# One W2 group on the other side of the fourth group of layer 0's scores

## The chip, the cores and the metric

The kernel runs on one core of a Trainium2 chip. The metric is device time in microseconds of one execution, as the median of several runs. TensorE (PE in the rows) multiplies matrices, with its weight loads shown as an engine of their own (PEld); VectorE is DVE, ScalarE is ACT, GpSimd is POOL, and SyncE (SP) issues the DMAs.

## What is computed

Two layers, one after the other, over x of 4 batches x 1024 tokens x 256 features and a context of 64 keys for each batch, in 16 heads of 16 features:

```python
# layer 0: cross-attention, projection, residual, layer norm
score = einsum('bhqd,bhkd->bhqk', query, key) * scale     # then masked
attn  = softmax(score); ctx = einsum('bhqk,bhkd->bhqd', attn, value)
x     = layernorm(q + ctx @ Wo.T + bo) * gamma + beta
# layer 1: causal cross-attention, residual, layer norm, feed-forward
att_h = layernorm(att + q) * ln_g + ln_b
out   = gelu(att_h @ W1.T + b1) @ W2.T + b2 + att_h       # W1: 256 -> 1024, W2: 1024 -> 256
```

## The kernel before, in words

The 4096 tokens are cut into eight tiles of 512 tokens. A tile goes through four stages, and a step of the program works on four tiles at a time: `tx` is in layer 0's attention, `ty` in layer 1's attention, `tv` (one older) in layer 1's norm, W1 and GELU, and `to` (the oldest) in W2 and the output. `run_steps` runs the same step function on each engine: tiles 0 to 2 written out one by one, tiles 3 to 6 in a loop that does two steps in each turn, tile 7 and the drain written out again. An engine does its instructions in the order in which its own step function issues them; engines meet only at semaphores.

Products are made in three matmuls each, of high and low parts (`split3`, lines 468 to 470): W2 has eight groups of hidden features (`FG` = 8) and two halves of the output (m = 0 and 1), so a call of `w2(to, m, g0, g1, ...)` issues three matmuls for each group from g0 up to, but not including, g1. For m = 0 each group waits for GpSimd's low part of its hidden features; for m = 1 no group waits.

What stands around the change, in TensorE's step function (`step`, from line 810):

- the first half of W2 for `to`, with the variance statistic of `ty` in it, then the mean statistic of `tv`
- four sub-tiles of layer 0's plain scores (`scores_max`, line 585), which are there only to find the maximum of each query. Each of the two matmul banks of a sub-tile waits until VectorE has reduced that bank for the sub-tile before (`mx_ready`, line 596; the reduction is line 1232)
- W2 groups of the second half between the sub-tiles
- ahead of the fourth sub-tile, a variance statistic for `tv` (`statistic`, line 742), which waits for GpSimd's sum of squares (line 1466). That sum follows ScalarE's square (line 1042), which follows VectorE's centring (line 1284)
- `turn_max` (line 602): the maxima are transposed (four transposes, line 610) after the last reduction; ScalarE negates them (line 981)
- the attention proper (`attention`, line 668): stacked scores with the negated maxima added by a matmul (lines 630 and 634), exponentials on ScalarE (line 995), values (lines 646 and 649).

VectorE's order in the same stretch (line 1319 on): the reductions for sub-tile 0, the centring, the reductions for sub-tile 1, the normal of `ty` (line 1267), the reductions for sub-tile 2, the output addition for W2's first half (line 1249), the reductions for sub-tile 3, then the low part of the normal and the output addition for the second half.

Of the kernel before, what the change touches and what calls it, by code (L numbers as in the profile page):

```python
# [52 lines left out]
FG = FF // P  # L53
# [70 lines left out]
def wait(eng, sem, n):  # L124

    if not isinstance(n, int) or n > 0:
        eng.wait_ge(sem, n)
# [9 lines left out]
def build(nc, xT, ctxT, maskT, wqT0, wkT0, wvT0, woT0, wqT1, wkT1, wvT1, w1T, w2T, vecs, bvs, consts, outT):  # L137
    with ExitStack() as ctx:
# [182 lines left out]
        def w2_bank(ty):  # L321

            return psA if ty is None else psP
# [139 lines left out]
        def _(pe):  # L463
            def split3(out, w_hi, w_lo, a_hi, a_lo, start, stop):

                k_n = len(w_hi)
                for k in range(k_n):
                    pe.matmul(out, w_hi[k], a_hi[k], start=start and k == 0, stop=False)  # L468
                    pe.matmul(out, w_hi[k], a_lo[k], start=False, stop=False)  # L469
                    last = pe.matmul(out, w_lo[k], a_hi[k], start=False, stop=stop and k == k_n - 1)  # L470
                return last
# [12 lines left out]
            def hold_clock(out, n):  # L484

                for _ in range(n):
                    pe.matmul(out[:, 0:P], f(ones[:]), f(ones[:]), start=True, stop=True)
# [17 lines left out]
            def values_1(b):  # L505
                if b == 0:
                    pe.wait_ge(loaded["wv1"], 16)
                    pe.wait_ge(att_ready[0], 1)
                context_values(raw_wv1, b)
# [75 lines left out]
            def scores_max(l, t, i):  # L585

                if i == 0:
                    wait(pe, q_hi_ready[l], t.count(KC, KC))
                    if l == 0:
                        wait(pe, mask_ready, t.count(1, 1))  # L590
                tok = slice(i * P, (i + 1) * P)
                masked = l == 0 or (t.half == 0 and i == 0)
                nm = nm0 if l == 0 else nm1
                for c in range(KC):
                    if i > 0:
                        wait(pe, mx_ready[l], t.count(SUB * KC, KC * (i - 1) + c + 1))
                    last = pe.matmul(psS[:, c, :], q_hi[l][:, c, tok], kb_hi[l][:, c, :], start=True, stop=not masked)  # L597
                    if masked:
                        last = pe.matmul(psS[:, c, :], nm[:, tok], tile_id[:], start=False, stop=True)  # L599
                    last.then_inc(sn_ready[l], 1)  # L600
# [139 lines left out]
            def statistic(out, src, done):  # L740

                pe.matmul(out, f(ones[:]), src, start=True, stop=True).then_inc(done, 1)  # L742
# [15 lines left out]
            def w2(t, m, g0, g1, ty, tv):  # L758

                if m == 0 and g0 == 0:  # L760
                    pe.wait_ge(wl_ready, W_ORDER["w2"])
                    if ty is not None:
                        wait(pe, att_ready[1], tv.count(KC, 1))
                    elif tv is None:
                        wait(pe, out_ready, t.count(KC, 0))
                sl = slice(m * P, (m + 1) * P)
                for g in range(g0, g1):
                    if m == 0:
                        wait(pe, h_lo_ready, t.count(FG, g + 1))
                    last = split3(w2_bank(ty)[:, m, :], [w2_hi[:, g, sl]], [w2_lo[:, g, sl]], [h_hi[:, g, :]], [h_lo[:, g, :]],  # L770
                                  g == 0, g == FG - 1)
                if g1 == FG:
                    last.then_inc(w2_done, 1)
# [36 lines left out]
            def step(tn, tx, ty, tv, to):  # L810
                if tx is None:
                    drain_step(ty, tv, to)
                    return
                most, quarter = FG - 3, FG // SUB
                first, second, third = ty is None, ty is not None and tv is None, tv is not None and to is None
                if third:
                    wait(pe, pr_ready[1], tv.count(PAIRS, PAIRS))
                    hold_clock(psS[:, 0, :], 9)
                if to is not None:
                    w2(to, 0, 0, most, ty, tv)  # L820
                if ty is not None:
                    wait(pe, sqsum_ready[0], ty.count(1, 1))
                    if tv is not None:
                        wait(pe, refined[1], tv.count(2 * KC, 2 * KC - 1))
                    statistic(psF[:, 1, :], sqsum[:], var_ready[0])
                if to is not None:
                    w2(to, 0, most, FG, ty, tv)
                if tv is not None:
                    wait(pe, att_ready[1], tv.count(KC, KC))
                    wait(pe, zsum_ready, tv.count(1, 1))  # L830
                    statistic(psF[:, 0, :], zsum[:], mean_ready)
                if tx.half == 0:
                    wait(pe, kb_ready[0], KB * tx.batch() + KC)
                for i in range(SUB):
                    if i == SUB - 1 and tv is not None:
                        wait(pe, dev_step[0], ty.count(2, 1))
                        wait(pe, sqsum_ready[1], tv.count(1, 1))
                        statistic(psF[:, 1, :], zsum[:], var_ready[1])
                    scores_max(0, tx, i)
                    if third and i < SUB - 1:  # L840
                        wait(pe, q_lo_ready[0], tx.count(KC, KC))
                        hold_clock(psA[:, 0, :], 3)
                    if first and i == 0:
                        pe.wait_ge(loaded["wv0"], 16)
                        pe.wait_ge(ctx_doubled, 1)
                    if first and i < SUB - 1:
                        context_values(raw_wv0, i)
                    if to is not None and i < SUB - 1:
                        w2(to, 1, i * quarter, (i + 1) * quarter, ty, tv)
                if to is not None:  # L850
                    w2(to, 1, FG - quarter, FG - 1, ty, tv)
                if first:
                    pe.wait_ge(consts_ready, 2)
                turn_max(0, tx, tx, ty)
                if first:
                    context_values(raw_wv0, B - 1)
                if to is not None:
                    w2(to, 1, FG - 1, FG, ty, tv)
                attention(0, tx, tn, tx, ty, tv, to)
                if ty is not None and ty.half == 0:  # L860
                    wait(pe, kb_ready[1], KB * ty.batch() + KC)
                if tv is not None:
                    w1(tv, 0, tx, ty)
                    w1(tv, 1, tx, ty)
                for i in range(SUB):
                    if ty is not None:
                        scores_max(1, ty, i)
                    if tv is not None:
                        w1(tv, 2 + i, tx, ty)
                    if i == 0 and first:  # L870
                        keys(1, raw_wk1, psA, 1)
                        folds_0()
                    if second and i < SUB - 1:
                        folds_1(*((0, FG - 2), (FG - 2, FG - 1), (FG - 1, FG))[i])
                if ty is not None:
                    turn_max(1, ty, tx, ty)
                if tv is not None:
                    w1(tv, FG - 2, tx, ty)
                    w1(tv, FG - 1, tx, ty)
                if first:  # L880
                    hold_clock(psS[:, 1, :], 5)
                mean_x(tx, ty)
                if first:
                    for b in range(B // 2):
                        values_1(b)
                    for m in range(KC):
                        for k in range(KC):
                            out_proj_half(tx, m, k, ty)
                    for b in range(B // 2, B):
                        values_1(b)  # L890
                    pe.wait_ge(bias_ready, 3)
                if second:
                    pe.wait_ge(bias_ready, 4)
                    pe.wait_ge(max_rows_ready, 1)
                    pe.wait_ge(consts_ready, len(raw_const))
                if ty is not None:
                    attention(1, ty, tn, tx, ty, tv, to)
                if tn is not None:
                    if ty is None:
                        q0(tn, 0)  # L900
                        q0(tn, 1)
# [641 lines left out]
```

## Time and profile before

| | us |
|---|---|
| median of 3 runs | 525.04 (524.62 to 526.03) |
| profiled execution, its own time | 527.35 |
| span of the profiled execution | 525.3 |
| TensorE busy | 496.8 |
| VectorE, ScalarE, GpSimd busy | 331.2, 301.6, 203.8 |

In the rows below, times run from the start of the span. A row of a time line gives the start, the duration, the engine, the line of the kernel, the operation, what is written and what is read, with the shapes; brackets at the end give the idle time of that engine ahead of the instruction and the engine that ended it. Matmuls follow one another before the one ahead has ended (its end is modelled), so the distance between two starts is what a matmul costs in a row of them.

The five steps with both a new and an old tile are called steps 1 to 5 here (tiles 3 to 7 as `tx`). Their fourth sub-tiles of scores lie at 172.9, 229.5, 284.6, 341.2 and 396.4 us.

### The profile page before, as it was taken

What the parts mean: (1) busy time and instruction counts of PE and PEld (TensorE: products, weight loads), DVE (VectorE), ACT (ScalarE), POOL (GpSimd) and SP (SyncE); (2) the same over time, 40 slices, a digit from 0 to 9 for tenths busy, and PEclk for the clock granted to TensorE, in tenths of its full rate; (3) what the DMA queues carried; (4) which work ended last, traced back from release to release, by engine and by line L of the source; (5) the groups of instructions that cost most, each with busy time, mean ns of one, the idle gap of its engine ahead of it and who ended that gap; (6) DMA issues with size and microseconds to landing.
All of it is one profiled execution on the core that took longest, in us unless ns stands there. A gap on an engine that the chain in (4) does not pass through costs nothing.

```text
span 525.3 us, 7145 instructions
## 1 busy us (share of the span) xinstructions
PE 496.8 (95%) x2318; PEld 337.0 (64%) x2318; DVE 331.2 (63%) x461; ACT 301.6 (57%) x459; POOL 203.8 (39%) x160
## 2 busy tenths in 40 slices
PE   8799698978999999999999999999999999899997
PEld 7556356655767677675767686667676776426776
DVE  4648756486748773887568764977487748834211
ACT  2166251627883687448863887278836884347580
POOL 6207003630563337611843076505633351005462
PEclk9999895989999999999999999999999999959999
DMA  8952614060505350343116240615051500600011
GB/s 259 231 181 52 167 36 103 0 163 0 121 3 125 95 124 15 83 122 83 41 41 158 62 96 0 162 40 120 3 127 49 121 4 0 158 4 0 1 41 40
DMA packets 36511, 42.40 MB, mean 81 GB/s; under 512 B 15634, under 2 KB 19348, under 8 KB 36484
## 3 DMA queue, kind: packets, MB, share of 16 engines
q1 hardware_dynamic: 34788, 41.07, 30.9%
q10 hardware_dynamic: 1696, 1.00, 0.8%
q8 instruction: 14, 0.23, 0.2%
q14 instruction: 13, 0.11, 0.1%
HBM read 11.41 MB, written 5.24 MB: 32 GB/s over the span
## 4 chain that ended last, share of the span: by engine, by line
PE 75%; DVE 6%; POOL 5%; ACT 5%; issue 4%; SPq 3%; DMA 1%; POOLq 0%; DVEq 0%; ACTq 0%
PE psP L468 9%; PE psP L470 8%; PE psP L469 8%; PE psS L630 6%; PE psS L597 5%; PE psA L475 4%; PE psA L477 4%; PE psA L476 4%; PE psF L742 3%; PE psF L646 3%; PE psS L634 3%; PE psP L646 3%; PE psF L649 3%; PE psP L649 2%; SPq L369 2%
## 5 line engine op out<-in xcount | busy, mean ns | idle before, releaser
L1479 POOL TENSOR_TENSOR h_lo<-h_f,h_hi 128x512 fp32r<-128x512 f32 x64 | 86.4, 1365 | 167.8 <-ACT h_hi L976 167.5
L1232 DVE TENSOR_REDUCE mx<-psS 128x8 f32<-128x512 f32 x128 | 82.4, 685 | 23.8 <-PE psS L597 12.9
L995 ACT ACTIVATE probs<-psS 128x512 f32<-128x512 f32 x128 | 70.3, 594 | 44.4 <-PE psS L634 18.3
L597 PE MATMUL psS<-kb_hi,q_hi 128*128 128x512 f32 x128 | 55.9, 471 | 4.0 <-DVE mx L1232 2.0
L630 PE MATMUL psS<-qs,ks 128*128 128x512 f32 x120 | 50.7, 438 | 5.7 <-DMA qs<-q_lo 5.3
L468 PE MATMUL psP<-n_hi,w_hi 128*128 128x512 f32 x128 | 52.4, 409 | 1.1 <-DVE n_lo L1272 0.6
L970 ACT ACTIVATE h_f<-psP,b1f 128x512 f32<-128x512 f32 x64 | 44.0, 687 | 12.9 <-PE psP L470 8.9
L469 PE MATMUL psP<-n_lo,w_hi 128*128 128x512 f32 x128 | 50.2, 392 | 0.0
L470 PE MATMUL psP<-n_hi,w_lo 128*128 128x512 f32 x128 | 50.1, 392 | 0.0
L630 PEld LDWEIGHTS psS<-qs,ks 128*128 128x128 f32 x120 | 23.1, 192 | 28.4 <-issue 12.4
L468 PE MATMUL psP<-h_hi,w_hi 128*128 128x512 f32 x96 | 40.8, 425 | 0.0
L976 ACT CAST h_hi<-h_f 128x512 fp32r<-128x512 f32 x64 | 39.8, 621 | 1.8
L469 PE MATMUL psP<-h_lo,w_hi 128*128 128x512 f32 x96 | 37.7, 392 | 0.0
L470 PE MATMUL psP<-h_hi,w_lo 128*128 128x512 f32 x96 | 37.7, 392 | 0.0
L597 PEld LDWEIGHTS psS<-kb_hi,q_hi 128*128 128x128 f32 x128 | 25.0, 196 | 17.2 <-DVE mx L1232 6.4
L1240 DVE TENSOR_TENSOR att<-psP,rinv 128x512 f32<-128x512 f32 x16 | 11.1, 692 | 38.4 <-ACT rinv L1011 38.4
L468 PEld LDWEIGHTS psP<-n_hi,w_hi 128*128 128x128 f32 x128 | 24.2, 189 | 15.9 <-issue 4.3
L1272 DVE TENSOR_TENSOR n_lo<-n,n_hi 128x1024 fp32r<-128x1024 f32 x15 | 18.3, 1221 | 20.2 <-ACT n_hi L1025 20.2
L1466 POOL TENSOR_TENSOR zsum<-h_f 128x512 f32<-128x512 f32 x7 | 14.9, 2130 | 40.8 <-ACT h_f L1042 40.8
L599 PE MATMUL psS<-tile_id,nm 128*128 128x512 f32 x72 | 28.9, 402 | 0.0
L470 PEld LDWEIGHTS psP<-n_hi,w_lo 128*128 128x128 f32 x128 | 24.2, 189 | 5.3
L469 PEld LDWEIGHTS psP<-n_lo,w_hi 128*128 128x128 f32 x128 | 24.2, 189 | 4.4
(171 smaller groups left out, 1063.9 us busy)
## 6 DMA issues: line engine op xcount, KB each, us to landing
qs<-q_hi SPq DMA_DIRECT2D x128, 128.0 KB, 2.4
qs<-q_lo SPq DMA_DIRECT2D x64, 128.0 KB, 2.4
x_raw<-in_xT SPq DMA_DIRECT2D x8, 512.0 KB, 4.2
outT<-res SPq DMA_DIRECT2D x16, 256.0 KB, 2.1
raw_w<-in_w1T SPq DMA_DIRECT2D x1, 1024.0 KB, 7.0
raw_w<-in_w2T SPq DMA_DIRECT2D x1, 1024.0 KB, 9.5
ks<-kt_hi_scratch SPq DMA_DIRECT2D x28, 32.0 KB, 2.0
raw_wq<-in_wqT SPq DMA_DIRECT2D x2, 256.0 KB, 4.5
```

What stands on the lines that cost most here:

```text
L468: pe.matmul(out, w_hi[k], a_hi[k], start=start and k == 0, stop=False)
L469: pe.matmul(out, w_hi[k], a_lo[k], start=False, stop=False)
L470: last = pe.matmul(out, w_lo[k], a_hi[k], start=False, stop=stop and k == k_n - 1)
L597: last = pe.matmul(psS[:, c, :], q_hi[l][:, c, tok], kb_hi[l][:, c, :], start=True, stop=not masked)
L599: last = pe.matmul(psS[:, c, :], nm[:, tok], tile_id[:], start=False, stop=True)
L630: last = pe.matmul(out, ks[l][:, p, :], qs[:, p // PPC, p % PPC, :], start=True, stop=l == 1 and t.half > 0)
L646: pe.matmul(dst[r:r + 2 * DH, 0, :], vb[l][:, p, :], probs[:, p % NPB, :], start=True, stop=True)
L970: act.activation(h_f[:, g % NHF, :], psP[:, g % 2, :], ACT.Gelu, bias=b1f[:, g:g + 1]).then_inc(h_ready, 1)
L976: act.copy(h_hi[:, g, :], h_f[:, g % NHF, :]).then_inc(h_hi_ready, 1)
L995: act.activation(probs[:, p % NPB, :], psS[:, p % 2, :], ACT.Exp, scale=SCALE).then_inc(pr_ready[l], 1)
L1232: dve.tensor_reduce(mx[l][:, i, c * HC:(c + 1) * HC], psS[:, c, :].rearrange("p (h k) -> p h k", k=KEYS), AXX, ALU.max).then_inc(mx_ready[ ...
L1479: pool.tensor_tensor(h_lo[:, g, :], h_f[:, g % NHF, :], f(h_hi[:, g, :]), ALU.subtract).then_inc(h_lo_ready, 1)
```

## The change

The second half's group 5 moves. Before, the groups lie as 0 and 1 behind scores 0, 2 and 3 behind scores 1, 4 and 5 behind scores 2, 6 behind scores 3 (ahead of the transposes), and 7 behind the transposes. After it, group 4 alone lies behind scores 2, and 5 and 6 behind scores 3. No other line changes, on any engine.

```diff
                     if to is not None and i < SUB - 1:
-                        w2(to, 1, i * quarter, (i + 1) * quarter, ty, tv)
+                        w2(to, 1, i * quarter, min((i + 1) * quarter, FG - 3), ty, tv)
                 if to is not None:
-                    w2(to, 1, FG - quarter, FG - 1, ty, tv)
+                    w2(to, 1, FG - 3, FG - 1, ty, tv)
```

Here `quarter` is 2 and `FG` is 8.

## Rows read from the trace of the kernel before

**Rows 1.** The page: busy time of the engines, and the chain's shares.
```profile
PE 496.8 (95%) x2318; PEld 337.0 (64%) x2318; DVE 331.2 (63%) x461; ACT 301.6 (57%) x459; POOL 203.8 (39%) x160
...
PE 75%; DVE 6%; POOL 5%; ACT 5%; issue 4%; SPq 3%; DMA 1%; POOLq 0%; DVEq 0%; ACTq 0%
```

**Rows 2.** TensorE's waits: who for whom, total us, times, longest us.
```profile
PE psF L610 <- DVE mx L1232: 4.2, 9, 0.9
...
PE psF L742 <- POOL zsum L1466: 1.0, 1, 1.0
```

**Rows 3.** Time line of TensorE in step 1, from group 5 to the transposes.
```profile
172.10 0.39 PE L470 MATMUL psP<-h_hi,w_lo 128*128 128x512 f32 x1
172.33 1.10 PE L742 MATMUL psF<-zsum,ones 128*128 128x512 f32 x2
...
174.19 0.40 PE L468 MATMUL psP<-h_hi,w_hi 128*128 128x512 f32 x1
...
174.65 0.39 PE L470 MATMUL psP<-h_hi,w_lo 128*128 128x512 f32 x1
175.27 0.60 PE L610 MATMUL psF<-ident,mx 128*16 128x128 f32 x4 [0.23 <-DVE mx L1232]
```

**Rows 4.** Time line of the weight loads at the start of step 1.
```profile
164.08 0.19 PEld L470 LDWEIGHTS psP<-h_hi,w_lo 128*128 128x128 f32 x1
164.31 0.42 PEld L742 LDWEIGHTS psF<-zsum,ones 128*128 128x128 f32 x2
```

**Rows 5.** Time line of the weight loads in step 1, around the move.
```profile
171.88 0.19 PEld L470 LDWEIGHTS psP<-h_hi,w_lo 128*128 128x128 f32 x1
172.30 0.30 PEld L742 LDWEIGHTS psF<-zsum,ones 128*128 128x128 f32 x2 [0.24 <-issue]
```

**Rows 6.** Time lines of GpSimd in steps 1 and 5: the sum of squares.
```profile
170.01 2.18 POOL L1466 TENSOR_TENSOR zsum<-h_f 128x512 f32<-128x512 f32 x1 [6.16 <-ACT h_f L1042]
...
393.44 2.32 POOL L1466 TENSOR_TENSOR zsum<-h_f 128x512 f32<-128x512 f32 x1 [6.13 <-ACT h_f L1042]
```

**Rows 7.** Time line of the weight loads in step 5.
```profile
395.87 0.30 PEld L742 LDWEIGHTS psF<-zsum,ones 128*128 128x128 f32 x2 [0.34 <-issue]
```

**Rows 8.** Time line of VectorE in step 1: the last four reductions, two to a row.
```profile
170.94 1.28 DVE L1232 TENSOR_REDUCE mx<-psS 128x8 f32<-128x512 f32 x2
...
173.92 1.29 DVE L1232 TENSOR_REDUCE mx<-psS 128x8 f32<-128x512 f32 x2 [1.10 <-PE psS L599]
```

**Rows 9.** Time line of TensorE in step 5, from group 6 to the transposes.
```profile
398.22 0.40 PE L470 MATMUL psP<-h_hi,w_lo 128*128 128x512 f32 x1
398.84 0.60 PE L610 MATMUL psF<-ident,mx 128*16 128x128 f32 x4 [0.22 <-DVE mx L1232]
```

**Rows 10.** Behind the transposes of step 1: time lines of ScalarE and the weight loads.
```profile
175.99 0.59 ACT L981 ACTIVATE nm<-psF 16x512 fp32r<-16x512 f32 x1 [1.17 <-PE psF L610]
...
176.62 0.19 PEld L634 LDWEIGHTS psS<-nm,select 128*128 128x128 f32 x1 [0.26 <-ACT nm L981]
```

**Rows 11.** Busy time by stretch: length, engines with instruction counts, granted clock, DMA, GB/s.
```profile
80.00:92.00 12.00, 10.42 (x29) 7.25 (x30) 7.23 (x12) 0.60 (x1) 4.04 (x3) 0.50 0.41 92
217.00:233.00 16.00, 15.35 (x64) 10.83 (x62) 14.48 (x21) 5.26 (x7) 6.26 (x5) 1.00 0.60 151
450.00:456.00 6.00, 5.45 (x22) 3.43 (x23) 4.86 (x8) 1.61 (x3) 1.28 (x1) 1.00 0.89 203
462.00:470.00 8.00, 7.37 (x22) 2.02 (x21) 1.22 (x1) 2.81 (x6) 0.00 (x0) 0.50 0.01 2
```

**Rows 12.** Start of step 2: TensorE's wait, GpSimd's sums, GpSimd's busy time between.
```profile
221.10 1.10 PE L742 MATMUL psF<-zsum,ones 128*128 128x512 f32 x2 [0.43 <-POOL zsum L1462]
...
211.97 1.28 POOL L1495 TENSOR_TENSOR sqsum<-h_f 128x512 f32<-128x512 f32 x1 [2.62 <-ACT h_f L1115]
219.66 1.29 POOL L1462 TENSOR_TENSOR zsum<-att 128x512 f32<-128x512 f32 x1
...
211.90:221.00 9.10, 8.82 (x8) 1.00 0.30 71
```

## The prediction

> **What bounds the kernel now.** I read the page first for the engine that sets the end. TensorE is busy for 95% of the span and holds 75% of the chain that ended last [rows 1]: a microsecond added to its queue in a step is a microsecond at the end, unless a later wait takes it up. Then I read TensorE's list of waits, for those that the moved group could fill or make. Two bear on it: the transposes of the maxima (L610), which wait for VectorE's last maximum, and the statistic (L742), which waits for GpSimd's sum of squares [rows 2]. The list makes the second look harmless (1.0 us, in one place, ahead of the five steps concerned). The time lines of the queue say otherwise.
>
> The edit touches the five steps that have both a new tile and an old one (tiles 3 to 7). In each, TensorE's queue around the move is now: scores 2, W2 groups 4 and 5 of the second half, statistic, scores 3, group 6, transposes, group 7. Group 5 goes behind scores 3. Nothing is added or taken away, no DMA moves, and the second half waits for no h_lo of its own. So two questions decide: does TensorE reach the statistic and scores 3 earlier, and does the later group fit into a wait that is idle anyway?
>
> **The front of the move: what 0.69 us earlier is worth.** A W2 group is three matmuls that start 0.23 us apart: group 6 starts at 174.19, its third matmul at 174.65, the next could start at 174.88, so a group takes 0.69 us [rows 3]. Without group 5 TensorE is ready for the statistic 0.69 us sooner. But is it the queue that holds the statistic? In step 1 its matmul starts at 172.33, exactly 0.23 us after the matmul before it, with no idle time shown [rows 3]. The weight loads tell more. A statistic that waits for nothing gets its weights 0.23 us after the load before it, beside the running matmul (164.08, then 164.31) [rows 4]. The statistic of the move loads at 172.30, 0.42 us after the load before it (171.88) [rows 5]: it was held. Who releases it? GpSimd's sum begins at 170.01 and takes 2.18 us, to 172.19, and the load starts 0.11 us later [rows 6]. In step 5 the sum ends at 393.44 + 2.32 = 395.76 and the load starts at 395.87, 0.11 us later again [rows 6, 7]. In steps 2, 3 and 4 the same lag is 0.12, 0.11 and 0.12 us. So in all five steps the statistic already starts when the sum lets it, and the queue arrives just in time. The sum hangs on the centring behind the first maximum, on ScalarE's square and on GpSimd, all of it fed from ahead of the move. It will not end sooner, and the statistic gains 0.00 us.
>
> Behind the statistic stand scores 3, then, through them, the last two maxima. Those on VectorE start at 173.92, as soon as the scores are there, and take 1.29 us, to 175.21; the transposes start at 175.27 [rows 3, 8]. With the statistic in its place all of these keep their times.
>
> **The back of the move: what the later group costs.** Before the transposes TensorE is ready at 174.88 and starts at 175.27: 0.39 us of waiting for the maxima. In step 5 it is 398.22 + 0.23 = 398.45 to 398.84, 0.39 us too [rows 3, 9]; steps 2 to 4 show 0.38 to 0.39. Group 5 lies in this wait now. It fills 0.39 us of it, and the other 0.69 - 0.39 = 0.30 us push the transposes back, to about 175.57 in step 1.
>
> Who waits for the transposes? ScalarE's negated maxima, which begin 0.12 us after them (at 175.99, to 176.58), and for those the masked score pairs, whose weight load at 176.62 is held by just that [rows 10]. The exponentials, the values and everything up to the next step follow. So 0.30 us stay on the path. Group 7 behind the transposes still covers the negation as it does now, and the output addition for the second half shifts with it.
>
> **The sum.** Five steps by 0.30 us are 1.5 us. Against the profiled execution, a span of 525.3 us becomes 526.8; its own time was 527.35 us, so 2.05 us lie around the span, and its span alone is about the median of the runs shown (525.04). I lay the difference on the median: 525.04 + 1.5 = 526.5 us, +0.29%. The ends for one step: -0.39 us, if nothing held the statistic and the whole wait at the transposes went; +0.69 us, if the maxima were late as well and the group filled nothing. Over five steps these are -1.95 and +3.45 us. I take +0.30, as the lag of 0.11 to 0.12 us stands in every one of the five.
>
> **The rivals.** *The queue held the statistic, not the sum* (faster). Then scores 3 begin up to 0.69 us earlier. The maxima before them end at 170.94 + 1.28 = 172.22 [rows 8], and need only be past for each half. The last maxima would end by about 174.5, and the transposes would start when the queue comes to them, at 174.88: 0.39 us earlier in each step, 525.04 - 1.95 = 523.1 us. For it: the matmul row, with no gap ahead of the statistic. Against it: five late weight loads at one lag. 7%.
>
> *The clock falls* (slower by more than a measurement's bound). The move makes TensorE stand still for 0.69 us more ahead of the statistic and 0.39 us less ahead of the transposes. The granted clock is 1.00 in the stretches of all five steps, the one of step 2 with 0.65 us idle in 16; it is 0.50, that is 1.2 of 2.4 GHz, in 80 to 92 us, and in 462 to 470 us, some microseconds after a stretch with 0.55 us idle in 6 [rows 11]. A fall of the first kind lasts 12 us, and work at half the clock takes twice as long, so it costs up to 6 us: 526.5 + 6 = 532.5 us. This decides if the longer stall brings the clock down in even one of the steps. Against it: idle time per step grows by only 0.30 us. 5%. The Trainium skill ("TensorE: Matmul & The Clock Gate", section "HAM oscillation — how this bites in real kernels") warns of waits between bursts of matmuls that throttle the clock again and again; here that would mean a fall in each step, which no such step shows now.
>
> *Part of the delay is taken up* (less slow). At the start of steps 2 and 4 TensorE stands for 0.43 us until GpSimd's residual sum [rows 12]. If that sum ran on a schedule of its own, it would swallow the 0.30 us of steps 1 and 3, and the cost would be 0.9 us, 525.9 us. Against it: GpSimd is busy for 8.82 of the 9.10 us back from there, to a sum at 211.97 that waited 2.62 us for ScalarE's square [rows 12], and that stands behind the exponentials of the same step, so it shifts too. 8%.
>
> **How the numbers follow.** The forecast has 80%, the rivals 7, 5 and 8%. A measurement of this kernel can tell 0.3%, 1.6 us, from no change; the forecast of 1.5 us lies at that edge. With the runs' own spread (524.62 to 526.03) I split it into 43 for within the bound and 37 for above it. The third rival falls within. Slower: 37 + 5 = 42%; same: 43 + 8 = 51%; faster: 7%. The range lays the whole spread of the runs shown, 1.4 us, below the third rival (525.9 - 1.4 = 524.5) and above the forecast (526.5 + 1.4 = 527.9); the first two rivals, 12%, lie outside.
>
> **What would show it.** In the changed profile the statistic's load should still start 0.11 us behind the sum's end, now with some 0.5 us of shown idle time ahead of it in each of the five steps (0.69 us less the 0.16 us by which a matmul's modelled end, 0.39 us, lies past the next start). The wait for the maxima ahead of the transposes should be gone, and the transposes should start 1.38 us behind the queue's end of scores 3 (six W2 matmuls by 0.23 us) instead of the 1.08 us of now (174.19 to 175.27). Five steps of this kind each 0.30 us longer, and everything else in place. The forecast is wrong if the statistic moves forward with the queue, if the sum of squares changes its length (2.18 to 2.32 us), if the clock shows a new fall, or if step length does not grow by what the transposes lost.

## The result, and the profile after

Over twelve runs each, the changed kernel takes 527.27 us and the kernel before 524.63 us; the ratio is 1.0051, 95% interval 1.0035 to 1.0068. That is 2.6 us slower (1.8 to 3.6), where 1.5 us were forecast. Two more series of the same pair gave 1.0043 (1.0023 to 1.0062) and 1.0043 (1.0022 to 1.0063), about 2.3 us; their medians differ by 1.9 and 2.0 us. The profiled execution of the changed kernel took 526.57 us, with a span of 524.5 us, less than the 525.3 us of the profile before. So the spans of two single profiles don't show the change, and the steps have to be compared one by one.

The page (engines, then the chain) against [rows 1]:

```profile
PE 494.3 (94%) x2318; PEld 336.2 (64%) x2318; DVE 332.3 (63%) x461; ACT 301.2 (57%) x459; POOL 202.1 (39%) x160
...
PE 61%; issue 11%; POOL 9%; DVE 6%; ACT 5%; SPq 5%; DMA 3%; POOLq 0%; ACTq 0%; DVEq 0%
```

The counts are the same. TensorE's share of the chain falls from 75 to 61%, and GpSimd's grows from 5 to 9%: the chain now runs through the sum of squares. TensorE's list of waits, against [rows 2], says where:

```profile
PE psF L610 <- DVE mx L1232: 3.0, 4, 0.9
...
PE psF L742 <- POOL zsum L1466: 2.6, 5, 0.6
```

The wait of the transposes for the maxima is gone in five places (nine before, four now); the wait of the statistic for the sum has come up in five, steps 1 to 5 (the one of before lay ahead of step 1). One wait has been traded for another. Step 1 shows the price, on TensorE's time line, against [rows 3]:

```profile
170.11 0.39 PE L470 MATMUL psP<-h_hi,w_lo 128*128 128x512 f32 x1
171.01 1.10 PE L742 MATMUL psF<-zsum,ones 128*128 128x512 f32 x2 [0.51 <-POOL zsum L1466]
...
172.87 0.39 PE L468 MATMUL psP<-h_hi,w_hi 128*128 128x512 f32 x1
...
174.02 0.39 PE L470 MATMUL psP<-h_hi,w_lo 128*128 128x512 f32 x1
174.25 0.60 PE L610 MATMUL psF<-ident,mx 128*16 128x128 f32 x4
```

Group 4 is done by the queue at 170.34, and the statistic starts at 171.01. From the statistic to the first W2 matmul behind scores 3 it takes 1.86 us, as it did (172.33 to 174.19). From there to the transposes it takes 1.38 us now and took 1.08 us. The weight loads and GpSimd's sum, in steps 1 and 5, against [rows 5 to 7]:

```profile
169.88 0.19 PEld L470 LDWEIGHTS psP<-h_hi,w_lo 128*128 128x128 f32 x1
170.98 0.30 PEld L742 LDWEIGHTS psF<-zsum,ones 128*128 128x128 f32 x2 [0.91 <-issue]
...
395.69 0.30 PEld L742 LDWEIGHTS psF<-zsum,ones 128*128 128x128 f32 x2 [1.01 <-issue]
```

```profile
168.69 2.17 POOL L1466 TENSOR_TENSOR zsum<-h_f 128x512 f32<-128x512 f32 x1 [6.17 <-ACT h_f L1042]
...
393.28 2.30 POOL L1466 TENSOR_TENSOR zsum<-h_f 128x512 f32<-128x512 f32 x1 [6.13 <-ACT h_f L1042]
```

The sum ends at 170.86 and 395.58, and the loads follow after 0.12 and 0.11 us: the lag of before, though the queue now comes 0.69 us sooner. VectorE's last maxima end at 173.89 (172.60 + 1.29), 0.36 us before the transposes, which wait for them no longer ([rows 8] has the wait of before):

```profile
172.60 1.29 DVE L1232 TENSOR_REDUCE mx<-psS 128x8 f32<-128x512 f32 x2 [1.08 <-PE psS L599]
```

The length of a step is best read from ScalarE's negated maxima behind the transposes (L981), from step 1 to step 5. In the kernel before that is 175.99 [rows 10] to this row:

```profile
399.48 0.59 ACT L981 ACTIVATE nm<-psF 16x512 fp32r<-16x512 f32 x1 [1.09 <-PE psF L610]
```

and in the changed kernel:

```profile
174.97 0.59 ACT L981 ACTIVATE nm<-psF 16x512 fp32r<-16x512 f32 x1 [1.47 <-PE psF L610]
...
399.61 0.59 ACT L981 ACTIVATE nm<-psF 16x512 fp32r<-16x512 f32 x1 [1.39 <-PE psF L610]
```

Four steps take 223.49 us before and 224.64 us after, 0.29 us more for each. The granted clock did not fall in them; the stretches of the first and the last of five steps (length, busy times, clock, DMA):

```profile
165.00:220.00 55.00, 54.15 (x267) 37.50 (x265) 38.18 (x52) 36.48 (x56) 28.08 (x22) 1.00 0.32 80
...
385.00:441.00 56.00, 55.33 (x269) 37.92 (x268) 40.39 (x57) 37.53 (x57) 18.69 (x15) 1.00 0.29 70
```

### The profile page after: what moved, and what is told of

Read it like the earlier page. It is cut to its first block, busy times and chain, and to the rows that moved or that the text cites. A ratio compares the mean times of both kernels' runs of the same rounds, so it can differ in the third digit from the quotient of the medians.

```text
span 524.5 us, 7145 instructions
## 1 busy us (share of the span) xinstructions
PE 494.3 (94%) x2318; PEld 336.2 (64%) x2318; DVE 332.3 (63%) x461; ACT 301.2 (57%) x459; POOL 202.1 (39%) x160
## 4 chain that ended last, share of the span: by engine, by line
PE 61%; issue 11%; POOL 9%; DVE 6%; ACT 5%; SPq 5%; DMA 3%; POOLq 0%; ACTq 0%; DVEq 0%
PE psP L468 7%; PE psP L469 6%; PE psP L470 6%; PE psS L630 6%; PE psA L475 4%; PE psA L477 3%; PE psA L476 3%; PE psS L597 3%; SPq L369 3%; PE psS L634 3%; PE psP L646 2%; PE psF L646 2%; POOL zsum L1466 2%; PE psP L649 2%; PE psF L649 2%
## 5 line engine op out<-in xcount | busy, mean ns | idle before, releaser
L1466 POOL TENSOR_TENSOR zsum<-h_f 128x512 f32<-128x512 f32 x7 | 13.8, 1974 | 40.6 <-ACT h_f L1042 40.6
```

The lines of the kernel that those rows point to most:

```text
L1466: pool.tensor_tensor(zsum[:], src[:, 0, :], src[:, 1, :], ALU.add).then_inc(sqsum_ready[1], 1)
```

## The experiments

Theory A is that of the prediction: GpSimd's sum holds the statistic and scores 3 in place, so the front of the move gains nothing, and at its back group 5 fills 0.39 us of the wait for the maxima and costs the other 0.30 us. The rivals are named in the expectations. All steps in one table, from the rows of L981 in steps 1 and 5 of each profile; the last column is a quarter of the distance, less that of the kernel before (its three profiles have 223.49, 223.44 and 223.42 us, so 55.86 us for a step).

| kernel | step 1 | step 5 | four steps | a step against before | ratio of times (95%) |
|---|---|---|---|---|---|
| before, again | 175.01 | 398.45 | 223.44 | 0.00 | 0.9983 (0.9962 to 1.0004) |
| before, third | 174.28 | 397.70 | 223.42 | -0.01 | 1.0001 (0.9983 to 1.0019) |
| after | 174.97 | 399.61 | 224.64 | +0.30 | 1.0051 (1.0035 to 1.0068) |
| after, again | 174.97 | 399.65 | 224.68 | +0.31 | 1.0043 (1.0023 to 1.0062) |
| after, third | 175.91 | 400.51 | 224.60 | +0.29 | 1.0043 (1.0022 to 1.0063) |
| two groups behind | 176.35 | 403.67 | 227.32 | +0.97 | 1.0080 (1.0051 to 1.0109) |
| group 6 ahead | 177.07 | 403.01 | 225.94 | +0.62 | 1.0050 (1.0026 to 1.0075) |
| before, short sum | 175.57 | 398.71 | 223.14 | -0.08 | 0.9977 (0.9960 to 0.9994) |
| after, short sum | 174.75 | 396.73 | 221.98 | -0.37 | 0.9965 (0.9947 to 0.9983) |
| before, statistic behind | 175.45 | 397.45 | 222.00 | -0.36 | 0.9948 (0.9925 to 0.9971) |
| after, statistic behind | 175.27 | 397.98 | 222.71 | -0.19 | 0.9973 (0.9956 to 0.9991) |
| after, normal later | 174.94 | 397.73 | 222.79 | -0.17 | 0.9974 (0.9948 to 1.0000) |

**One more group behind scores 3.** The edit, shown against the changed kernel:

```diff
-                        w2(to, 1, i * quarter, min((i + 1) * quarter, FG - 3), ty, tv)
+                        w2(to, 1, i * quarter, min((i + 1) * quarter, FG - 4), ty, tv)
                 if to is not None:
-                    w2(to, 1, FG - 3, FG - 1, ty, tv)
+                    w2(to, 1, FG - 4, FG - 1, ty, tv)
```

> Group 4 moved behind scores 3 as well, so that groups 4, 5 and 6 stand between scores 3 and the transposes. Theory A: nothing is left of the wait at the transposes, so this group costs its whole 0.69 us: each step 0.99 us longer than in the kernel before, 5.0 us in all, about 529.6; the idle time ahead of the statistic grows from 0.51 to about 1.2 us. Rival Q (TensorE's queue holds the statistic and scores 3, not the sum): scores 3 move forward with the queue and the step stays within 0.3 us of the changed kernel.

A step takes 0.97 us more than before, 0.67 us more than in the changed kernel: the second group costs all of itself. TensorE's time line in step 1 has the idle time ahead of the statistic:

```profile
171.71 1.10 PE L742 MATMUL psF<-zsum,ones 128*128 128x512 f32 x2 [1.19 <-POOL zsum L1466]
...
175.64 0.60 PE L610 MATMUL psF<-ident,mx 128*16 128x128 f32 x4
```

1.19 us where the changed kernel has 0.51: the queue comes 0.68 us sooner, and nothing starts sooner. Rival Q, that the queue holds the statistic, falls.

**Group 6 ahead, the move the other way.**

```diff
                     if to is not None and i < SUB - 1:
-                        w2(to, 1, i * quarter, (i + 1) * quarter, ty, tv)
-                if to is not None:
-                    w2(to, 1, FG - quarter, FG - 1, ty, tv)
+                        w2(to, 1, i * quarter, (i + 1) * quarter + (i == SUB - 2), ty, tv)
```

> The move the other way: group 6 ahead of the statistic and scores 3, with nothing between scores 3 and the transposes. Theory A: the statistic is just held by the sum in the kernel before, so the queue reaches it 0.69 us late less the 0.19 us by which its weight load was held, and scores 3, the maxima and the transposes follow: 0.6 to 0.7 us longer in each step, 3.0 to 3.5 us in all, about 527.9. The wait ahead of the transposes grows from 0.39 to about 1.08 us. Rival Q: the same here or 3.5 us; this run does not part the two, it shows whether the kernel before is the best place of the group.

The step takes 0.62 us more. The time line of the weight loads shows the statistic free of the sum (its two loads take 0.41 us, beside a running matmul, as in [rows 4]); TensorE's shows the wait ahead of the transposes (L1230 is line 1232 of the kernel before):

```profile
173.26 0.41 PEld L742 LDWEIGHTS psF<-zsum,ones 128*128 128x128 f32 x2
```

```profile
175.04 0.40 PE L599 MATMUL psS<-tile_id,nm 128*128 128x512 f32 x1
176.35 0.60 PE L610 MATMUL psF<-ident,mx 128*16 128x128 f32 x4 [0.92 <-DVE mx L1230]
```

From 175.04 + 0.23 to 176.35 it is 1.08 us of waiting, as expected. With either group on the wrong side the step is longer: of the four placings that were run, with the sum ending where it does, the one of the kernel before is the best.

**The sum cut short, in both kernels.** In the five steps GpSimd doubles the squares of one half of the features instead of adding the two halves, so the variance of layer 1's norm is taken from half of the features there.

```diff
-            def square_sum(t, src):
-                wait(pool, sq_ready[1], t.count(1, 1))
+            def square_sum(t, src, short=False):
+                if not short:
+                    wait(pool, sq_ready[1], t.count(1, 1))
+                if short:
+                    wait_alone(pool, gpsimd_passed, (sq_ready[1], t.count(1, 1)))
+                    pool.tensor_scalar(zsum[:], src[:, 0, :], 2.0, 0.0, ALU.mult, ALU.add).then_inc(sqsum_ready[1], 1)
+                    return
...
-                        square_sum(tv, sq)
+                        square_sum(tv, sq, to is not None)
```

> The changed kernel with GpSimd's sum of squares cut short in the five steps: it doubles one of the two halves of the features instead of adding them, so the variance of layer 1's norm is taken from half of the features. Theory A: the sum ends about 1 us earlier and no longer holds the statistic, so TensorE's queue does. Then the move pays: scores 3 start 0.69 us earlier than in the changed kernel, no idle time stands ahead of the statistic, and each step is 0.7 us shorter than in the changed kernel and 0.4 us shorter than in the kernel before: about 2 us faster than before. Rival D (something other than the sum holds the statistic or scores 3, as the maxima of sub-tile 2): the step stays within 0.15 us of the changed kernel.

> The kernel before with the same short sum (the variance of layer 1's norm from half of the features in the five steps). Theory A: the weight load of the statistic, held by 0.19 us, gets ahead again, but TensorE's queue comes to the statistic no sooner: 0.08 us for each step, 0.4 us in all. So the same move is worth -0.3 us a step with the short sum and +0.3 us with the sum as it is. Rival D: no difference to the kernel before, and none between the two kernels with the short sum other than the +0.3 us a step of the full one.

In the changed kernel (time lines of GpSimd, the weight loads and TensorE):

```profile
169.60 1.04 POOL L1469 TENSOR_SCALAR zsum<-h_f 128x512 f32<-128x512 f32 x1 [6.62 <-ACT h_f L1042]
```

```profile
170.75 0.30 PEld L742 LDWEIGHTS psF<-zsum,ones 128*128 128x128 f32 x2 [0.25 <-issue]
```

```profile
170.78 1.10 PE L742 MATMUL psF<-zsum,ones 128*128 128x512 f32 x2
...
174.03 0.60 PE L610 MATMUL psF<-ident,mx 128*16 128x128 f32 x4
```

The sum ends at 170.64. Counted from the start of the maxima of sub-tile 1 that is 2.90 us, where the changed kernel has 3.56 us: 0.66 us sooner, and not the 1 us that I expected, as the shorter sum also starts later (6.62 us of idle time ahead of it, 6.17 us in the changed kernel). The statistic's weight load follows it by 0.11 us, and by 0.11 to 0.12 us in all five steps, so the statistic has moved forward with the sum and is still held by it; only the queue now arrives at the same moment, as in the kernel before. The statistic has no idle time ahead of it, and the step is 0.37 us shorter than before and 0.67 us shorter than in the changed kernel. In the kernel before, the same short sum sets the weight load free (0.22 to 0.23 us behind the load ahead of it in all five steps) and is worth 0.08 us, and the wait at the transposes stays (TensorE's waits from 165 to 403 us):

```profile
PE psF L610 <- DVE mx L1232: 1.1, 5, 0.2
```

This is the run that parts the theories. The same move of the same group costs 0.30 us a step with the sum as it is, and gains 0.29 us (-0.37 against -0.08) with a sum that ends 0.66 us sooner. Rival D, that something else holds scores 3, falls. The gain is less than the 0.39 us that the prediction's first rival priced; the load that is still held, which cost 0.08 us a step in the kernel before, makes up most of the difference.

**The statistic behind scores 3,** in the kernel before and in the changed one, the same edit:

```diff
                 for i in range(SUB):
+                    scores_max(0, tx, i)
                     if i == SUB - 1 and tv is not None:
                         wait(pe, dev_step[0], ty.count(2, 1))
                         wait(pe, sqsum_ready[1], tv.count(1, 1))
                         statistic(psF[:, 1, :], zsum[:], var_ready[1])
-                    scores_max(0, tx, i)
```

> The kernel before, with the held statistic moved behind scores 3, so that scores 3 follow group 5 at once. Theory A: scores 3 start 0.54 us earlier, the last maxima end about 1 us earlier, the wait of 0.39 us ahead of the transposes goes, and the transposes start 0.39 us earlier; ScalarE has the later statistic's logarithm and exponential ahead of the negated maxima, so these start only about 0.2 us earlier: five steps by 0.2 us, 1.0 us faster, about 523.7. Rival C (ScalarE's order makes the later statistic cost more than that): no change or up to 1 us slower, with the negated maxima waiting for ScalarE and not for the transposes.

It gained more than expected, 0.36 us a step where 0.2 us were, and in time it is faster than both kernels: 0.9948 (0.9925 to 0.9971). TensorE's and ScalarE's time lines in step 1:

```profile
171.99 0.39 PE L470 MATMUL psP<-h_hi,w_lo 128*128 128x512 f32 x1
172.22 0.39 PE L597 MATMUL psS<-kb_hi,q_hi 128*128 128x512 f32 x1
...
173.14 1.02 PE L742 MATMUL psF<-zsum,ones 128*128 128x512 f32 x2
...
174.68 0.60 PE L610 MATMUL psF<-ident,mx 128*16 128x128 f32 x4
```

```profile
174.92 0.63 ACT L1017 ACTIVATE zsum<-zsum 128x512 f32<-128x512 f32 x1
...
175.45 0.57 ACT L981 ACTIVATE nm<-psF 16x512 fp32r<-16x512 f32 x1
```

From the last matmul of group 5 to the transposes it takes 2.69 us, where it took 3.17 us (172.10 to 175.27 in [rows 3]), and TensorE waits nowhere in the five steps but for the residual sum at the start of steps 2 and 4. ScalarE's later exponential ends at 175.55 by its row, the transposes at 175.28, and the negated maxima start at 175.45: 0.17 us behind the transposes instead of 0.12 us. So ScalarE's order costs 0.05 us in step 1, and 0.13 us in steps 2, 4 and 5, where the kernel before has 0.04 us and this one 0.17 us; I expected 0.2 us. Rival C falls.

> The changed kernel's order of groups with the statistic behind scores 3. Theory A: scores 3 are not held by the sum now, but their second bank is held by the maximum of sub-tile 2 (end at 172.22 in the first profile of the kernel before, where the queue would come at 172.1), so of the 0.69 us some 0.1 to 0.2 us are lost: 0.15 to 0.25 us longer in each step than the kernel before with the statistic behind, 0.15 to 0.25 us shorter than the kernel before: 0.7 to 1.2 us faster than that in all. Rival D: as slow as the changed kernel, 1.5 us over the kernel before.

With group 5 behind scores 3 the step is 0.19 us shorter than before, half the gain of the run above. A weight load of scores 3, then TensorE's time line of scores 3 and the statistic:

```profile
171.16 0.19 PEld L597 LDWEIGHTS psS<-kb_hi,q_hi 128*128 128x128 f32 x1 [0.31 <-DVE mx L1232]
```

```profile
171.16 0.50 PE L597 MATMUL psS<-kb_hi,q_hi 128*128 128x512 f32 x1
171.50 0.39 PE L599 MATMUL psS<-tile_id,nm 128*128 128x512 f32 x1
171.76 0.50 PE L597 MATMUL psS<-kb_hi,q_hi 128*128 128x512 f32 x1
172.09 0.39 PE L599 MATMUL psS<-tile_id,nm 128*128 128x512 f32 x1
172.32 1.02 PE L742 MATMUL psF<-zsum,ones 128*128 128x512 f32 x2
```

Scores 3 take 1.16 us here (171.16 to 172.32) and 0.92 us in the run above (172.22 to 173.14). Both banks are held a little by the maxima of sub-tile 2, and behind each held matmul the next comes after 0.33 to 0.34 us instead of 0.23 us. So even without the sum the queue has one group too few ahead of scores 3; group 5 is useful there.

**The sum made short without leaving anything out.** In the changed kernel, VectorE's normal of layer 0 moves behind the maximum of sub-tile 2:

```diff
+                maximum(0, tx, 2)
                 if tv is not None:
                     normal(0, ty)
-                maximum(0, tx, 2)
```

> The changed kernel with VectorE's normal of layer 0 (line 1267, 1.2 us from two arrays in SBUF) behind the maximum of sub-tile 2 instead of ahead of it, so that GpSimd's sum of squares, which takes 2.2 to 2.3 us beside the normal where the sum of the same shape at the start of a step takes 1.3 us, lies beside a maximum that reads PSUM. Theory L (the sum is stretched by the normal, as the Trainium skill, SBUF page, section on its two separate sides, would have it): the sum takes about 1.3 us, ends about 0.9 us earlier, no idle time stands ahead of the statistic, and each step is 0.3 to 0.5 us shorter than in the changed kernel, near or a little under the kernel before: within 1 us of it. Rival M (any work of VectorE stretches it, or GpSimd's own length does): the sum stays over 2 us, the statistic stays held, and the step is within 0.1 us of the changed kernel or longer.

GpSimd's, VectorE's and TensorE's time lines in step 1:

```profile
168.99 1.29 POOL L1466 TENSOR_TENSOR zsum<-h_f 128x512 f32<-128x512 f32 x1 [6.16 <-ACT h_f L1042]
170.24 3.03 POOL L1419 TENSOR_TENSOR kb_hi<-kt_hi,head 128x512 fp32r<-128x512 f32 x2
```

```profile
169.68 1.29 DVE L1232 TENSOR_REDUCE mx<-psS 128x8 f32<-128x512 f32 x2 [0.80 <-PE psS L599]
170.88 1.48 DVE L1267 SCALAR_TENSOR_TENSOR n<-c,sqsum 128x1024 f32<-128x1024 f32 x1
```

```profile
170.41 0.39 PE L470 MATMUL psP<-h_hi,w_lo 128*128 128x512 f32 x1
170.64 1.02 PE L742 MATMUL psF<-zsum,ones 128*128 128x512 f32 x2
...
174.22 0.60 PE L610 MATMUL psF<-ident,mx 128*16 128x128 f32 x4 [0.25 <-DVE mx L1232]
```

The sum takes 1.29 us instead of 2.17 us, in all five steps 1.29 to 1.30 us, and the statistic follows the queue. The step is 0.47 us shorter than in the changed kernel and 0.17 us shorter than before; the wait for the maxima is partly back, as the normal now stands ahead of the last of them. So the sum that held the move back was itself stretched by a neighbour on another engine. The Trainium skill ("SBUF — State Buffer", section "SBUF: two separate sides") says that a VectorE instruction with two inputs in SBUF and a GpSimd instruction that reads SBUF lock a shared pair of ports against each other: the one that starts first has it for its whole length. The normal has two such inputs, the maximum reads PSUM, and the trace agrees: 2.17 us beside the one, 1.29 us beside the other. Rival M falls. The conflict has moved rather than gone: beside the later normal, GpSimd's key blocks (L1419, in steps 1, 3 and 5) take 3.03 us where the changed kernel has 2.04 us, and the normal 1.48 us instead of 1.22 us in step 1, at a place for which TensorE's list of waits shows no wait. The kernel before with this order of VectorE was not run.

**The rest of the difference.** Five steps by 0.30 us are 1.5 us; the three series say 2.6, 2.3 and 2.3 us by their ratios, and 2.6, 1.9 and 2.0 us by their medians.

> The changed kernel itself, a second profile and more times. Theory A (each of the five steps loses 0.30 us, since the statistic is held by GpSimd's sum and group 5 fills only 0.39 us of the wait for the maxima): the distance from one sum of squares to the next is again 0.27 to 0.33 us longer than in the kernel before, in all steps, and whatever else differs lies ahead of step 1 or behind step 5, where the granted clock falls; the medians differ by 1.5 us plus what the clock does there. Rival B (the longer stall lowers the clock within a step, or makes some steps much longer): in a run whose span is 526 us or more, at least one step is longer by 1 us or more, with a granted clock under 1.00 between 165 and 400 us.

> The kernel before itself, a second profile. Both theories: the distances from one sum of squares to the next are again 56.58, 55.17, 56.58, 55.23 us to 0.05 us, with a granted clock of 1.00; the lengths ahead of step 1 and behind step 5 differ from the first profile by up to 1.5 us, with the length of the stretches at the lower clock. If so, what the two kernels differ by beyond 1.5 us lies in those stretches.

> The changed kernel again, for the rest of 0.4 to 1.1 us by which the medians differ beyond the 1.5 us of the five steps. Theory A (the rest is chance in the lengths ahead of step 1 and behind step 5): the interval holds 1.0029, the steps are again 0.30 us longer each, and the two outer lengths lie within those that the kernel before shows (174.7 to 176.0 us to the negated maxima of step 1 without the 0.30 us of that step, 123.5 to 125.9 us behind those of step 5). Rival E (the move also lengthens the stretches at the lower clock): the ratio stays at 1.004 to 1.005 and the outer lengths lie above those of the kernel before by 0.5 to 1 us.

> The kernel before again, beside it on the same chip, for a third profile of the outer lengths and for what two series of the same kernel differ by. Theory A: 1.000 within the interval, with outer lengths that differ from the two earlier profiles by up to 2 us. Rival E: the outer lengths of the kernel before stay below those of the changed kernel in each profile.

No profile of the changed kernel shows a step that is longer by more than 0.35 us or a clock under 1.00 between 165 and 400 us, so rival B falls, for the executions that were profiled. What is left must lie ahead of step 1 or behind step 5. The kernel before takes 175.99, 175.01 and 174.28 us to the negated maxima of step 1, and 125.8, 123.6 and 123.5 us behind those of step 5 (spans of 525.3, 522.0 and 521.2 us). The changed kernel takes 174.67, 174.67 and 175.61 us (less the 0.30 us of step 1) and 124.9, 123.6 and 124.6 us (spans of 524.5, 523.2 and 525.1 us). The means of the two sums are 299.4 and 299.3 us: no difference in these six, and the mean spans differ by 1.4 us. Behind step 5 the kernel before alone varies by 2.3 us, more than the 1.5 to 2 us that I expected, with the clock at its lower level for part of the time. Stretches from 440 to 480 us of the kernel before, of the same again, and of the changed kernel's three profiles (the clock is the third number from the end):

```profile
440.00:480.00 40.00, 37.40 (x135) 20.17 (x133) 23.64 (x33) 17.26 (x25) 4.67 (x4) 0.83 0.21 53
```

```profile
440.00:480.00 40.00, 36.89 (x141) 20.55 (x140) 23.29 (x33) 18.31 (x28) 7.68 (x7) 0.91 0.21 53
```

```profile
440.00:480.00 40.00, 35.71 (x138) 20.00 (x137) 23.79 (x34) 17.98 (x26) 5.41 (x5) 0.91 0.21 53
```

```profile
440.00:480.00 40.00, 35.69 (x143) 20.58 (x142) 23.82 (x34) 18.24 (x27) 6.83 (x6) 0.96 0.21 53
```

```profile
440.00:480.00 40.00, 37.26 (x140) 20.64 (x139) 24.71 (x34) 17.42 (x26) 4.84 (x4) 0.87 0.21 53
```

The same kernel has 0.83 in one execution and 0.91 in another. But the share of the lower clock does not give the length by itself: at 0.91 the kernel before has 123.6 us behind step 5 and the changed kernel 124.9 us. In that profile of the changed kernel TensorE waits for VectorE in this stretch:

```profile
473.22 0.47 PE L468 MATMUL psP<-n_hi,w_hi 128*128 128x512 f32 x1 [1.41 <-DVE att L1244]
```

This wait is 1.40 or 1.41 us in six of the seven profiles of kernels with group 5 behind scores 3, and at most 0.52 us in the six with group 5 ahead of them. The lengths behind step 5 are 124.9 us in five of those seven and in none of those six, but their means, 124.7 and 124.3 us, differ by only 0.4 us. So rival E, that the move lengthens these stretches, has something for it and is not shown. Chance alone is not excluded either: the interval of the first series (from 1.8 us) leaves 1.5 us out, those of the other two hold it, and other kernels differ from their steps by as much. The kernel before, again, is 0.9 us faster by its ratio with equal steps; its short sum 1.2 us, where its steps have 0.4 us; its statistic behind scores 3 2.7 us, where its steps have 1.8 us. Where the 0.4 to 1.1 us beyond 1.5 us come from stays open.

## Why the prediction was right, and where it was not

- *The front of the move gains 0.00 us.* Right, in all five steps. The statistic kept its lag of 0.11 to 0.12 us to the sum, and stood 0.49 to 0.61 us idle, where some 0.5 us were forecast. Two further runs, with one group more and with a shorter sum, show that it is the sum: the statistic stays in place when the queue comes sooner, and moves forward when the sum ends sooner.
- *The back costs 0.69 - 0.39 = 0.30 us a step.* Right: 0.29 to 0.31 us in three profiles, with 1.38 us from the first W2 matmul behind scores 3 to the transposes, to the hundredth.
- *Nothing takes the delay up.* Right: the wait at the start of step 2 is 0.41 us where it was 0.43 us, and four steps grew by four times the same. The third rival fell with it.
- *The queue held the statistic* (first rival): it fell. With the short sum the move does gain, 0.29 us a step where this rival priced 0.39 us. So its price was near for a kernel whose sum ends 0.66 us sooner.
- *The clock falls* (second rival): not in the steps. The granted clock is 1.00 in the stretches of all five steps, with 0.49 to 0.61 us of waiting ahead of the statistic in the changed kernel, and with 1.15 to 1.30 us where two groups lie behind. The Trainium skill ("TensorE: Matmul & The Clock Gate", section "HAM oscillation — how this bites in real kernels") warns of waits for DMAs between bursts of matmuls that throttle the clock again each time; these waits for GpSimd did not.
- *The size of the sum.* Here the prediction missed. I laid the five steps' 1.5 us, +0.29%, on the median and gave more to "within 0.3%" (51%) than to "slower" (42%). The runs say +0.43 to +0.51%, which is slower, though only the first of the three intervals (from 1.0035) lies wholly above 0.3%. The term that was short is the one that I set to nothing, all that lies outside the five steps: 0.8 to 1.1 us more than I had turned up in the ratios (0.4 to 1.1 us in the medians), and the profiles don't show where. That the time, 527.27 us, lies inside the range of 524.5 to 527.9 us is in part luck: the 1.4 us that I had added for the spread of the runs covers it, and my base of 525.04 us, a median of three runs, lies 0.41 us above the 524.63 us of twelve.

## What to carry to other kernels

A gap on the busiest engine can be filled only by work that is not needed earlier for something else: before moving work into it, ask whether the place that the work leaves is held by another engine, and read that from the weight loads, not from the matmuls, since a matmul without idle time ahead of it can still have been released by a semaphore at that very moment. If it is held, move the waiting instruction instead: the statistic behind scores 3 removed the same gap and gained 0.5%, where the group behind scores 3 lost about that. And compare steps with steps, since stretches at a lower clock elsewhere can outweigh a change of 1 us in a single profile.

## What I had not expected

GpSimd's sum takes 1.29 us or 2.14 to 2.32 us with the same shapes, by what VectorE does beside it, and a sum that ended 0.66 us sooner was enough to turn the sign of a move on TensorE. A matmul whose weight load was held costs more than its wait: the next one came 0.33 to 0.34 us behind it instead of 0.23 us. And the same kernel's time behind step 5 was 123.5 us in one execution and 125.8 us in another, with the clock from 440 to 480 us at 0.91 and 0.83.
